# First attention: alternating output and sum banks, a fold in two parts, TensorE's sums added to VectorE's running sum

## The edit

The output and sum banks change places from tile to tile (outputs 6, 7, 6, 7; sums 7, 6, 7, 6). The bank that a tile's first product overwrites now held the sums of the tile before, so that product waits for VectorE's reading of them, and the first of TensorE's sums (group 1) waits for ScalarE's copy. VectorE adds TensorE's sums to its running sum ahead of the last group of the same tile, where it added them to the tile's finished sums after the first group of the next tile. The fold moves from group 6 to group 8 (the head of the second tile) on TensorE and is cut in two: outputs, a unit of scores, denominators, the next unit of scores, and then the product. VectorE takes its part of the fold after TensorE's sums of the first tile and ahead of group 7, and begins its first transpose once the outputs alone are folded.

```diff
@@ -338,7 +338,7 @@
     RUNS = 2 * HEADS
     RING_S, RING_P = 3, 4
     LAG = 2
-    FOLD_AT = 6
+    FOLD_AT = 8
     PE_SUMS = (1, 5)
     v0 = big[0].rearrange("p (t c) -> p t c", c=C)
     image = big[1].rearrange("p (f j c) -> p f j c", f=2, j=SUB)
@@ -354,7 +354,12 @@
     rden = big[5][:, 3136:3136 + SUB]
     numT, denT, quot = (big[5][:, 3648 + 512 * b:4160 + 512 * b] for b in range(3))
     bound = [big[5][:, 3104 + b:3105 + b] for b in range(2)]
-    PS_O, PS_D = 6, 7
+
+    def out_bank(t):
+        return 6 + t % 2
+
+    def sum_bank(t):
+        return 7 - t % 2
 
     FILL = 4 * SQ
     FILLS = SLOT_ROWS // P // FILL
@@ -407,7 +412,7 @@
     s_ready, exp_done, pv_done, sum_done = sem("s_ready"), sem("exp_done"), sem("pv_done"), sem("sum_done")
     sum_step, ones_ready = sem("sum_step"), sem("ones_ready")
     o_copied, den_done, acc_done = sem("o_copied"), sem("den_done"), sem("acc_done")
-    fold_done, image_done, rden_done = sem("fold_done"), sem("image_done"), sem("rden_done")
+    num_folded, fold_done, image_done, rden_done = sem("num_folded"), sem("fold_done"), sem("image_done"), sem("rden_done")
     quot_done, turn_done = sem("quot_done"), sem("turn_done")
 
     with nc.Block() as block:
@@ -473,7 +478,7 @@
                 if t == 0:
 
                     act.wait_ge(fold_done, n + 1)
-                nc.scalar.activation(outT[:, 512 * t:512 * t + 512], ps[:, PS_O, :], ACT.Copy).then_inc(o_copied, 1)
+                nc.scalar.activation(outT[:, 512 * t:512 * t + 512], ps[:, out_bank(t), :], ACT.Copy).then_inc(o_copied, 1)
 
             def run(n, hp, hb, half):
                 act.wait_ge(vh_ready, hp * 4 + 2 * (hb + 1))
@@ -501,21 +506,24 @@
             nc.vector.memset(ones, 1.0).then_inc(ones_ready, 1)
             dve.sem_inc(sum_done, 3)
 
-            def add_pe_sums(n, t):
+            def add_pe_sums(n, t, ch):
 
                 dve.wait_ge(pv_done, n * NG + (RING_P + GROUPS * t + PE_SUMS[-1] + 1))
-                dve.wait_ge(acc_done, n * TILES + (t + 1))
-                d = den[:, 512 * t:512 * t + 512]
-                nc.vector.scalar_tensor_tensor(out=d, in0=ps[:, PS_D, :], scalar=1.0 / D, in1=d,
-                                               op0=ALU.mult, op1=ALU.add).then_inc(den_done, 1)
+                ch.wait()
+                half = acc[:, 0:512]
+                ch.step(nc.vector.scalar_tensor_tensor(out=half, in0=ps[:, sum_bank(t), :], scalar=1.0 / D, in1=half,
+                                                       op0=ALU.mult, op1=ALU.add))
+                ch.wait()
+                dve.sem_inc(den_done, 1)
 
             def fold(n):
 
 
-                dve.wait_ge(fold_done, n + 2)
+                dve.wait_ge(num_folded, n + 1)
                 at = 2 * (FOLD_PLACE % RING_S)
                 nc.vector.transpose(numT.rearrange("p (j d) -> p j d", d=D),
                                     ps[:, at, :].rearrange("p (c j) -> p j c", j=SUB)).then_inc(turn_done, 1)
+                dve.wait_ge(fold_done, n + 2)
                 nc.vector.transpose(denT.rearrange("p (j d) -> p j d", d=D),
                                     ps[:, at + 1, :].rearrange("p (c j) -> p j c", j=SUB)).then_inc(turn_done, 1)
                 dve.wait_ge(turn_done, n * 2 + 3)
@@ -528,11 +536,13 @@
 
             def run(n, hp, hb, half):
                 first_run = isinstance(n, int) and n == 0
-                ch = Chain(dve, sum_step, n * (NDV - TILES))
+                ch = Chain(dve, sum_step, n * NDV)
                 for t in range(TILES):
                     first = True
                     for g in range(GROUPS * t, GROUPS * (t + 1)):
-                        if g == FOLD_AT and not first_run:
+                        if g % GROUPS == GROUPS - 1:
+                            add_pe_sums(n, t, ch)
+                        if g == FOLD_AT - 1 and not first_run:
                             fold(n - 1)
                         if not by_pe(g):
                             dve.wait_ge(exp_done, n * NU + (RING_S + 2 * g + 2))
@@ -544,11 +554,6 @@
                                 dve.wait_ge(sum_done, n * NDV + (3 + upto[g]))
                                 ch.link(nc.vector.tensor_tensor(out=acc, in0=acc, in1=tmp[g % 2], op=ALU.add))
                             first = False
-                        if g % GROUPS == 0:
-                            if t > 0:
-                                add_pe_sums(n, t - 1)
-                            elif not first_run:
-                                add_pe_sums(n - 1, TILES - 1)
                     if t == 0:
                         dve.wait_ge(fold_done, n + 1)
                     nc.vector.tensor_tensor(out=den[:, 512 * t:512 * t + 512], in0=acc[:, 0:512],
@@ -556,7 +561,6 @@
                     dve.wait_ge(acc_done, n * TILES + (t + 1))
 
             runs(dve, run)
-            add_pe_sums(RUNS - 1, TILES - 1)
             fold(RUNS - 1)
 
         @block.tensor
@@ -595,9 +599,9 @@
                 pe.wait_ge(exp_done, n * NU + (RING_S + 2 * g + 2))
                 if r == 0:
 
-                    pe.wait_ge(o_copied, n * TILES + (t + 1))
+                    pe.wait_ge(den_done, n * TILES + (t + 1))
                 for j in range(4):
-                    last = nc.tensor.matmul(ps[32 * j:32 * j + 32, PS_O, :], vh[hb][:, 4 * r + j, :],
+                    last = nc.tensor.matmul(ps[32 * j:32 * j + 32, out_bank(t), :], vh[hb][:, 4 * r + j, :],
                                             probs[:, g % RING_P, j, :], start=(r == 0), stop=(r == GROUPS - 1),
                                             tile_position=(0, 32 * j))
                 if not by_pe(g):
@@ -607,40 +611,49 @@
 
                 t, r = g // GROUPS, g % GROUPS
                 if r == PE_SUMS[0]:
-                    pe.wait_ge(den_done, n * TILES + (t + 1))
+                    pe.wait_ge(o_copied, n * TILES + (t + 1))
                 for j in range(4):
-                    last = nc.tensor.matmul(ps[32 * j:32 * j + 32, PS_D, :], ones, probs[:, g % RING_P, j, :],
+                    last = nc.tensor.matmul(ps[32 * j:32 * j + 32, sum_bank(t), :], ones, probs[:, g % RING_P, j, :],
                                             start=(r == PE_SUMS[0]), stop=(r == PE_SUMS[-1]), tile_position=(0, 32 * j))
                 last.then_inc(pv_done, 1)
 
-            def fold(n):
-
+            def fold(bank, w, a):
+                for t in range(TILES):
+                    last = nc.tensor.matmul(ps[32 * t:32 * t + 32, bank, :], w, a[:, 512 * t:512 * t + 512],
+                                            start=True, stop=True, tile_position=(0, 32 * t))
+                return last
+
+            def fold_num(n):
 
                 pe.wait_ge(o_copied, n * TILES + (TILES + 1))
-                pe.wait_ge(den_done, n * TILES + (TILES + 1))
-                at = 2 * (FOLD_PLACE % RING_S)
-                for bank, w, a in ((at, cst[:, C_FOLD:C_FOLD + D], outT), (at + 1, ones, den)):
-                    for t in range(TILES):
-                        last = nc.tensor.matmul(ps[32 * t:32 * t + 32, bank, :], w, a[:, 512 * t:512 * t + 512],
-                                                start=True, stop=True, tile_position=(0, 32 * t))
-                last.then_inc(fold_done, 1)
+                fold(2 * (FOLD_PLACE % RING_S), cst[:, C_FOLD:C_FOLD + D], outT).then_inc(num_folded, 1)
+
+            def fold_den(n):
+
+                pe.wait_ge(acc_done, n * TILES + TILES)
+                fold(2 * (FOLD_PLACE % RING_S) + 1, ones, den).then_inc(fold_done, 1)
 
             def run(n, hp, hb, half):
                 first_run = isinstance(n, int) and n == 0
                 pe.wait_ge(heads_loaded[hb], hp * 128 + 128)
                 pe.wait_ge(vh_ready, hp * 4 + 2 * (hb + 1))
                 for g in range(NG):
-                    if g == FOLD_AT and not first_run:
+                    folding = g == FOLD_AT and not first_run
+                    if folding:
                         ring_free(n, FOLD_PLACE)
-                        fold(n - 1)
+                        fold_num(n - 1)
                     scores(n, hb, half, 2 * g)
+                    if folding:
+                        fold_den(n - 1)
+                        scores(n, hb, half, 2 * g + 1)
                     if g >= LAG:
                         m, mb, w = n, hb, g - LAG
                     else:
                         m, mb, w = n - 1, hb if half else 1 - hb, NG + g - LAG
                     if g >= LAG or not first_run:
                         weighted(m, mb, w)
-                    scores(n, hb, half, 2 * g + 1)
+                    if not folding:
+                        scores(n, hb, half, 2 * g + 1)
                     if by_pe(w) and (g >= LAG or not first_run):
                         summed(m, w)
 
@@ -649,7 +662,8 @@
                 weighted(RUNS - 1, 1, g)
                 if by_pe(g):
                     summed(RUNS - 1, g)
-            fold(RUNS - 1)
```

(3 more changed lines are left out.)

## The program it belongs to

```python
def _L0_conv_ref(x, w_qkv, w_proj, temperature):
    qkv = jnp.einsum('oc,bcs->bos', w_qkv, x.reshape(b, c, hw))
    q, k, v = ...                                   # 8 heads, each 4096 x 32
    q = _l2norm(q)
    k = _l2norm(k)
    attn = jnp.einsum('bhsd,bhtd->bhst', q, k) * temperature[None]
    attn = jax.nn.softmax(attn, axis=-1)
    out = jnp.einsum('bhst,bhtd->bhsd', attn, v)
    out = out.transpose(0, 2, 1, 3).reshape(b, c, h, w)
    return jnp.einsum('oc,bchw->bohw', w_proj, out)
```

## Where the time went without the edit

| what | value |
|---|---|
| median of 3 runs | 2908.96 us |
| time of the profiled execution | 2908.21 us |
| its span | 2906.4 us |
| busy over the whole span: PE, DVE, ACT, POOL | 92%, 81%, 74%, 33% |
| 200 to 1200 us of the span (inside the first attention): PE, DVE, ACT busy | 933.05, 887.83, 963.70 us |
| L543, sum of a group's two units (DVE), mean of one | 1239 ns |
| L545, its addition to the running sum (DVE), mean of one | 1239 ns |
| L517 and L519, the two transposes of a fold (DVE), between 200 and 1250 us | x15 each, 717 and 673 ns |
| L587, a unit's scores (PE): 8 matmuls | 0.61 us from first start to last end |
| L624, one half of a fold (PE): 8 matmul records | 1.04 us from first start to last end |

### Profiler output for the unedited kernel

The page is one execution under the profiler, slowest core; times in us unless marked ns, Lnnn a source line. Parts: engine busy times, 40 slices in busy tenths (PEclk is TensorE's granted clock), DMA queues, the critical chain, the costliest instruction groups (busy, mean ns, idle before and its releaser), DMA issues. The chain is left out here.

```text
span 2906.4 us, 70966 instructions
## 1 busy us (share of the span) xinstructions
PE 2663.2 (92%) x24258; PEld 1841.6 (63%) x24258; DVE 2342.6 (81%) x4825; ACT 2138.6 (74%) x3183; POOL 956.2 (33%) x875
## 2 busy tenths in 40 slices
PE   5879999899999999977989999999999978999998
PEld 2343333333333334435578989888898968999997
DVE  7848989888988888875767777777777767999997
ACT  1269999999999999971057777777777756777775
POOL 1300000000000000000024545444454556999997
PEclk9989999999999999998989999999999988999999
DMA  3279201010101010004100000000000016777775
GB/s 110 80 216 325 53 2 31 3 31 2 31 3 31 2 31 2 2 23 136 35 14 21 26 23 24 24 23 26 22 26 24 23 54 210 222 222 221 221 227 130
DMA packets 169351, 212.95 MB, mean 73 GB/s; under 512 B 15872, under 2 KB 153472, under 8 KB 167040
## 3 DMA queue, kind: packets, MB, share of 16 engines
q1 hardware_dynamic: 154560, 190.32, 21.4%
q0 software_dynamic: 14528, 19.40, 3.2%
HBM read 133.49 MB, written 76.19 MB: 72 GB/s over the span
## 5 line engine op out<-in xcount | busy, mean ns | idle before, releaser
L488 ACT ACTIVATE big<-ps,big 128x1024 f32<-128x1024 f32 x1024 | 1052.5, 1159 | 39.4 <-PE ps L587 36.2
L587 PE MATMUL ps<-big 128*32 128x512 f16 x8192 | 571.5, 381 | 41.3 <-DVE big L519 17.3
L600 PE MATMUL ps<-big 128*32 128x512 f32 x4096 | 537.6, 595 | 46.3 <-ACT big L476 46.0
L587 PEld LDWEIGHTS ps<-big 128*32 128x32 f16 x8192 | 235.9, 97 | 527.0 <-issue 330.6
L543 DVE TENSOR_TENSOR big<-big 128x1024 f32<-128x1024 f32 x320 | 396.5, 1239 | 99.2 <-ACT big L488 78.9
L1033 POOL TENSOR_TENSOR w_parts<-extra,w_parts 128x512 fp32r<-128x512 f32 x256 | 329.7, 1293 | 438.0 <-ACT w_parts L1260 435.7
L545 DVE TENSOR_TENSOR big<-big 128x1024 f32<-128x1024 f32 x320 | 396.3, 1239 | 11.0
L452 POOL COPY big<-big 128x512 f32 (+1 forms) x16 | 22.4, 1400 | 1099.0 <-DVE big L526 1099.0
L1674 POOL TENSOR_TENSOR e_parts<-big,e_parts 128x512 fp32r<-128x512 f32 x228 | 306.8, 1827 | 20.9 <-ACT e_parts L1767 20.9
L1244 ACT ACTIVATE big<-ps 128x512 f32<-128x512 f32 x256 | 149.5, 596 | 213.0 <-PE ps L1095 178.1
L1093 PE MATMUL ps<-v_hi,w_parts 128*128 128x256 f32 x1024 | 305.4, 298 | 0.0
(11 more groups left out here) (208 smaller groups left out, 5924.5 us busy)
## 6 DMA issues: line engine op xcount, KB each, us to landing
big<-w_in SPq DMA_DIRECT2D x78, 1024.0 KB, 8.0
x_slots<-big SPq DMA_DIRECT2D x34, 1040.0 KB, 11.9
big<-qk_scr SPq DMA_DIRECT2D x64, 256.0 KB, 6.4
big<-x_slots SPq DMA_DIRECT2D x39, 260.0 KB, 2.7
qk_scr<-big SPq DMA_DIRECT2D x64, 128.0 KB, 1.9
big<-b_in SPq DMA_DIRECT2D x39, 128.0 KB, 8.3
big<-x_in SPq DMA_DIRECT2D x8, 512.0 KB, 7.6
big<-xT_in SPq DMA_DIRECT2D x4, 1024.0 KB, 10.5
```

The source lines that it names most:

```text
L488: nc.scalar.activation(probs[:, g % RING_P, 2 * (u % 2):2 * (u % 2) + 2, :], ps[:, at:at + 2, :], ACT.Exp, bias=bound[hb]).then_inc(exp_do ...
L587: last = nc.tensor.matmul(ps[32 * j:32 * j + 32, at + a, :], kst[hb][:, P * k + 32 * j:P * k + 32 * j + 32], qst[hb][:, 2048 * half + 512 ...
L600: last = nc.tensor.matmul(ps[32 * j:32 * j + 32, PS_O, :], vh[hb][:, 4 * r + j, :], probs[:, g % RING_P, j, :], start=(r == 0), stop=(r == ...
```

## Timing with the edit

Run time went down by 0.66%.

The changed kernel takes 2889.61 us (median of 4 runs, 2889.24 to 2890.6) against 2908.77 us before (median of 4): 19.2 us less, a ratio of 0.9934 with a 95% interval of 0.992 to 0.9948. The prediction was 2895 us, 2885 to 2904. All ratios here compare fast executions alone; one of the ten executions of the kernel with banks and sums alone took 5489.08 us and is left out of its ratio (its median of 2906.13 us counts all ten, that of the other nine is 2905.96). The profiled execution after the change has a span of 2887.5 us, 18.9 us less than before.

A forecast was written before the change was run, and what follows sets the result against it. The prediction took ScalarE's exponentials to set the pace where the change acts. It summed 2909 - 14 (0.95 us x 15 folds) = 2895 us, range 2885 to 2904.

The forecast's parts named there:

- ScalarE sets the pace: Between 200 and 1250 us: ScalarE's exponentials wait only 38.2 us, so everything the change can win there is about 38 us.
- TensorE's 43.5 us of waiting for the copy: TensorE's wait for the copy of outputs, 60 places: alternating banks remove it, but ScalarE runs through it, so counted as zero.
- The loss at a fold: ScalarE's idle time at each of 15 folds: 2.35 us before, about 1.4 after, saving 0.95 us x 15 = 14 us.
- the transposes stay late: VectorE's transposes at a fold follow TensorE's sums: scores ready after 5.5 us, ScalarE has 4.1 in hand, about 1.4 idle.
- The end of the stage may give another 0.5 us.: End of the stage, with less behind the last group: a possible further saving of 0.5 us.
- The strongest way to the slower side, late release by VectorE: VectorE releases the exponentials' ring late; ScalarE waits some 0.2 us in each of 64 tiles, 2920 us; slower has chance 0.06.

## Review

### Why the prediction was right, and where its sum was off

The prediction said 2895 us, faster, and 2889.61 us were measured, inside its range. Of the 18.9 us between the profiled executions, 15.1 lie between the first and the last copy of outputs, where the prediction put its 14; the rest lies at the two ends of the stage, and part of it isn't the change's doing. The main cause is the fold's new place (a fold brings a run's outputs and denominators together in a place of PSUM that the scores also use), group 8 with VectorE's part ahead of group 7: with the alternating banks and the early sums alone, and the fold left as it was, the kernel took 2906.13 us against 2909.05, and the time from the first copy of outputs to the last was 1092.26 us against 1092.41. With the whole change it was 1077.30 us, and a tile with a fold went from 19.38 to 18.28 us. With the fold alone moved, and banks and sums as before, a tile with a fold took 17.40 us and the kernel 2893.41 us. No run moved TensorE's part and VectorE's part separately.

- **That ScalarE sets the pace, and TensorE's 43.5 us of waiting for the copy are worth nothing.** Right in sum. The run with banks and sums alone had none of that wait left and won 0.15 us in the stage. A wait is paid only if the engine that sets the pace runs dry of it, and in the kernel before ScalarE ran on without a gap across those waits (16 units in 16.2 to 16.4 us).
- **The loss at a fold: 2.35 us before, about 1.4 after, 0.95 us x 15 = 14 us.** Right in mechanism, and nearly in size, partly by luck, since two misses offset each other. The gaps went from 2.16 to 1.23 us at twelve folds and only from 1.56 to 1.33 at the last three, 12.0 us in all (the 2.35 held four longer gaps that belong to no fold, 6.4 us, and those stayed). The stretch with the 15 folds is 15.1 us shorter, for six gaps became two, and a unit behind a gap takes 1.11 us where one in a string takes 1.01 to 1.02, a term that the prediction left out. The Trainium skill, "ScalarE: Activation LUTs", section "What ACT_TABLE_LOAD costs", says that activations back to back overlap by about 93 ns; the trace agrees, with 1.11 against 16.20 / 16 = 1.01 us.
- **That the transposes stay late, behind TensorE's sums, and end the loss.** Right. The prediction had the next scores ready 5.5 us behind the last exponential of group 6 and 4.1 us of work in ScalarE's hands; measured are 5.56 us (602.45 to 608.01) and 4.33 us, which leaves the 1.23 us of gaps. (Its 4.9 us until the place is free is more than the 4.55 to which the durations that it names add up; 4.90 were measured, since VectorE also stood still between its steps.) With the two steps exchanged on VectorE the gap fell from 1.05 to 0.18 us and the kernel took 2876.40 us. With the two halves of the fold in one piece it took 2889.98 us, no different from the change: the cut was not what earned the gain inside the stage.
- **"The end of the stage may give another 0.5 us."** Mis-sized: 3.13 us. The half of the last fold that needs the outputs alone no longer waits for VectorE's last addition. So that half (1.68 us) and its transpose (0.64 us) run beside other work. The other half ran in 1.06 us instead of 1.96, which isn't the change's doing: two further kernels with the same instructions there (the changed one with the fold in one piece inside the stage, and the changed one with VectorE's fold ahead of TensorE's sums) took 1.94 and 1.93 us for it. The stretch from the last copy to the next stage took them 8.36 and 8.37 us, the changed kernel 7.51 and the kernel before 10.64. So some 2.3 us belong to the change, and the prediction had this term at 0.5. Why the same instructions took 1.06 us in one and 1.94 in another is open.
- **Not in the sum: the first tile,** 1.79 us shorter, 19.20 us from the first exponential to the first copy against 20.99. The granted clock from 180 to 200 us is 0.90 before and 1.00 after, with the same instructions up to the last group. It took 19.20 to 19.48 us in all four experiments too, the one whose first tile is that of the kernel before among them, so this isn't the change's doing. The cause is open.
- **The strongest way to the slower side, late release by VectorE,** did not come about as a loss in sum: the three tiles between two folds take 49.82 us together after (609.03 to 658.85) and 49.79 before (617.32 to 667.11). Within them the last tile of a run is some 0.2 us longer (16.96 against 16.76) and the other two are shorter, all without gaps; why is open. A late VectorE does cost where another engine waits for it: in the kernel with the fold alone moved, VectorE read TensorE's sums so late that TensorE waited 1.52 us, and 17.7 of the 28.5 us won at the folds were given back.

What removed that wait is, by the order of the instructions, the earlier addition of TensorE's sums, ahead of the tile's last group, and not a second bank as such. With alternating banks the sums must be read before the next tile's first product; with fixed banks they may be read until the next tile's first sum, which is later. In the kernel that has VectorE's fold ahead of that addition, the reading of the sums ends at 603.53 us, the next tile's first product starts at 604.27 and its first sum at 607.29. What the alternation gives is room for ScalarE's copy of the outputs, and that wait was worth nothing in sum. So a kernel with fixed banks, the early addition and the moved fold might be as fast; no run here shows it. The Trainium skill, "PSUM — Partial Sum Buffer", section "Summary: rules for kernel authors", has the rule that the alternation follows: what is read while matmuls run should lie in another bank. The trace agrees that the waits for the copy then go, 43.5 us of them.

And the change has VectorE's steps in a costly order: it put the sums ahead of the fold on VectorE, where they lie in the way. With the two steps exchanged the tile with a fold takes 17.40 us.

### What to carry to other kernels

Price a step that borrows a shared buffer by the time until the buffer is free and filled again, less the work that the pacing engine has in hand meanwhile (here 5.56 less 4.33 us, counted from the last exponential that VectorE needs before it reads); how it is cut up in between did not matter here (2889.98 and 2889.61 us). On the engine that reads last, put what frees the buffer first, and anything that may wait behind it: that exchange alone was worth 13 us. Take the times of several kernels that share a stretch of instructions before crediting a change with it: the end of the stage took 7.51, 8.36 and 8.37 us with the same ones. And an idle total of an engine that is not the pacing one says little: 43.5 us of it were removed for 0.15 us in that stretch.

### What the runs showed of the hardware that was not expected

In these traces VectorE's additions with two inputs in SBUF slow down beside some of GpSimd's copies. In the run with the fold alone moved, an addition of 128 x 512 (L556) took 1.53 us beside GpSimd's copy of the next head's values (L441), and 0.69 us at the next fold, where that copy doesn't come:

```profile
681.85 0.69 DVE L556 TENSOR_TENSOR big<-big 128x512 f32<-128x512 f32 x1
```

A run with the copy behind its fold lasted 68.89 us and one without it 68.04; the difference of 0.85 us is about that of the addition, 0.84. In the changed kernel the same slowing is there (L559 took 1.53 us) and costs nothing that shows, runs with and without the copy lasting 68.1 us alike. The Trainium skill, "GPSIMD Engine Reference", section "Specifications", says that GpSimd shares its SBUF interfaces with VectorE and contends with instructions that have two SBUF inputs; the trace agrees, with 0.69 against 1.53 us.
